# A graph network's middle and output stages: two operations of ScalarE moved or added

**Profiler page.** The page is one execution under the profiler, slowest core; times in us unless marked ns, Lnnn a source line. Parts: engine busy times, 40 slices in busy tenths (PEclk is TensorE's granted clock), DMA queues, the critical chain, the costliest instruction groups (busy, mean ns, idle before and its releaser), DMA issues. The chain is left out here.

```text
span 3130.8 us, 65560 instructions
## 1 busy us (share of the span) xinstructions
PE 2128.5 (68%) x14712; PEld 1739.5 (56%) x14713; DVE 1981.0 (63%) x5172; ACT 1169.5 (37%) x3603; POOL 1925.3 (61%) x2138
## 2 busy tenths in 40 slices
PE   5566899974777777667667565566666666666750
PEld 3334799963666666555555443455555555555550
DVE  5555222234777777777777564577777777777767
ACT  1000355541444444444444432244444444434443
POOL 3600122237777777777777356777777777777726
PEclk6655899985666666666666576566666666666655
DMA  7789211124444444444444513444444444444442
GB/s 214 221 256 270 96 37 38 37 67 133 126 132 132 125 132 132 131 131 131 133 131 119 50 43 100 132 131 132 132 132 129 127 132 124 131 130 131 116 39 82
DMA packets 274897, 384.84 MB, mean 123 GB/s; under 512 B 120652, under 2 KB 206620, under 8 KB 274524
## 3 DMA queue, kind: packets, MB, share of 16 engines
q0 software_dynamic: 80768, 220.05, 25.1%
q1 hardware_dynamic: 144476, 163.04, 16.5%
q10 hardware_dynamic: 49536, 0.55, 0.9%
HBM read 360.42 MB, written 23.02 MB: 122 GB/s over the span
## 5 line engine op out<-in xcount | busy, mean ns | idle before, releaser
L1353 POOL DMA_INDIRECT wide<-kv,a_source x1664 | 1628.2, 978 | 513.3 <-issue 479.3
L1388 PE MATMUL psum<-wide,a_hot 128*128 128x136 f32 x3328 | 774.2, 401 | 138.3 <-DVE acc L1588 136.9
L1377 PE MATMUL psum<-wide,a_hot_t 128*128 x4992 | 648.9, 282 | 251.6 <-DVE a_product L1505 218.5
L1388 PEld LDWEIGHTS psum<-wide,a_hot 128*128 128x128 f32 x3328 | 661.5, 286 | 188.3 <-DVE acc L1588 119.7
L1377 PEld LDWEIGHTS psum<-wide,a_hot_t 128*128 128x128 bf16 x4992 | 518.2, 117 | 392.7 <-issue 309.6
L1588 DVE TENSOR_TENSOR acc<-acc,psum 128x136 f32 x1664 | 488.4, 294 | 263.7 <-issue 51.0
L1454 ACT ACTIVATE a_hot<-iota_n,a_spot 128x128 f32<-128x128 f32 x1664 | 526.6, 390 | 36.4 <-PE psum L1388 36.2
L1505 DVE TENSOR_TENSOR a_product<-psum,wide 128x512 f32<-128x512 f32 x416 | 286.9, 690 | 375.5 <-DMA wide<-kv,a_source 246.3
L1446 ACT ACTIVATE a_edge_q<-psum 128x16 f32<-128x16 f32 x416 | 76.6, 184 | 1128.5 <-PE psum L1388 1006.6
L1458 ACT ACTIVATE a_hot<-a_hot,ones 128x512 f32<-128x512 f32 x416 | 300.2, 722 | 13.6
L1508 DVE TENSOR_REDUCE a_score<-a_product 128x16 f32<-128x512 f32 x416 | 286.2, 688 | 14.2
(11 more groups left out here) (264 smaller groups left out, 2199.9 us busy)
## 6 DMA issues: line engine op xcount, KB each, us to landing
acc<-in_edge_attr SPq DMA_DIRECT2D x344, 192.0 KB, 3.4
a_place<-places SPq DMA_DIRECT2D x104, 512.0 KB, 3.8
wide<-kv,a_source POOLq DMA_INDIRECT x1664, 2.9
kv<-acc SPq DMA_DIRECT2D x49, 128.0 KB, 1.7
kv<-p_pairs SPq DMA_DIRECT2D x24, 256.0 KB, 2.1
c_node<-drec ACTq DMA_DIRECT2D x344, 1.5 KB
a_cut<-breaks SPq DMA_DIRECT2D x208, 8.1 KB
acc<-in_x SPq DMA_DIRECT2D x49, 64.0 KB, 1.8
```

The lines of the kernel that those rows point to most:

```text
L1353: pool.indirect_dma_start(out=ring[:, at.b, n, :], out_offset=None, in_=kv[:, :], in_offset=bass.IndirectOffsetOnAxis(ap=source[at.b][:, n ...
L1377: last = pe.matmul(query_out(q)[:, t, :], hot_t[:, b, q * QUAD + t, :], rows, start=(s == 0), stop=(s == SPLIT - 1), skip_group_check=True)
L1388: last = pe.matmul(sum_out(q, t), hot[q % 2][:, t, :], ring[:, (at.b + back) % 2, q * QUAD + t, LEAD:KV], start=True, stop=True, skip_grou ...
```

**Old kernel.**

| What | Value |
|---|---|
| median of three runs (lowest, highest) | 3131.45 us (3130.98, 3133.41) |
| profiled execution, its own time | 3133.3 us |
| its span | 3130.8 us |
| busy PE, DVE, ACT, POOL | 2128.5, 1981.0, 1169.5, 1925.3 us |
| one step of the stage between the layers, steady (GpSimd's low part to the next) | 4.50 us |
| GpSimd's four operations of such a step | 0.69, 0.87, 0.61, 0.73 us |
| VectorE's sum of messages and edge terms there (256 columns, GpSimd idle) | 0.43 us |
| ScalarE's maximum with zero there (256 columns) | 0.42 us |
| two steps of the output stage, steady | 5.38 us |
| GpSimd's three operations of an output step | 0.73, 0.62, 0.72 to 0.88 us |
| VectorE's `mean_values` there (256 columns), beside GpSimd or alone | 0.70 or 0.42 us |
| function table loads of ScalarE in the output stage | 1, of 1.283 us |

**Computes.**

```python
def _tconv(x, src, dst, ea, Wq, bq, Wk, bk, Wv, bv, We, Ws, bs):
    q, k, v = (x @ Wq + bq), (x @ Wk + bk), (x @ Wv + bv)      # each reshaped to (n, H, C)
    e = (ea @ We).reshape(-1, H, C)
    alpha = jnp.einsum('ehc,ehc->eh', q[dst], k[src] + e) / jnp.sqrt(jnp.float32(C))
    ...
    w = ex / (denom[dst] + 1e-16)
    msg = (v[src] + e) * w[:, :, None]
    return jax.ops.segment_sum(msg, dst, num_segments=n).reshape(n, D) + x @ Ws + bs

h = jax.nn.relu(_tconv(x, ...))        # layer 1
h = jax.nn.relu(_tconv(h, ...))        # layer 2
x = _layernorm(x + h, axis=-1)         # output
```

**Modification.** Between the layers, ScalarE's step now takes the middle part of the query of group g-3 before it raises the rows of group g+2, and not after. In the output stage ScalarE gets a new operation for each group, `raise_sums`, the maximum of the sums with zero in place, with a semaphore of its own; VectorE's `join` waits for that and is a plain addition. ScalarE raises group g+1 at the start of step g.

```diff
@@ project_stage, ScalarE
             def step(g, k, left):
                 copy_cols(g, k)
+                if not early(g, 2):
+                    split_mid(g - 3, 1 - k)
                 if left >= 2:
                     raise_rows(g + 2, k)
-                if not early(g, 2):
-                    split_mid(g - 3, 1 - k)
                 if not early(g, 0):
                     split_high(g - 1, 1 - k)
@@ output_stage, ScalarE
+            def raise_sums(g, k):
+                n = size(g)
+                act.wait_ge(summed, g + 1)
+                act.activation(merged(sums[k][:, 0:n, :]), merged(sums[k][:, 0:n, :]), ACT.Relu).then_inc(raised, 1)
...
             def step(g, k, left):
+                if left >= 1:
+                    raise_sums(g + 1, 1 - k)
                 if not early(g, 0):
                     norm(g - 1, 1 - k)
                 root(g, k)
 
+            raise_sums(0, 0)
             two_rolled(act, step)
@@ output_stage, VectorE
             def join(g, k):
                 n = size(g)
-                dve.wait_ge(summed, g + 1)
+                dve.wait_ge(raised, g + 1)
                 dve.wait_ge(back_in[k], turns(g, k, 16) + 16)
                 if not early(g, 1):
                     dve.wait_ge(normed, 2 * (g - 1))
-                dve.scalar_tensor_tensor(merged(res[k][:, 0:n, :]), merged(sums[k][:, 0:n, :]), 0.0, merged(back[k][:, 0:n, :]),
-                                         ALU.max, ALU.add).then_inc(joined, 1)
+                dve.tensor_tensor(merged(res[k][:, 0:n, :]), merged(sums[k][:, 0:n, :]), merged(back[k][:, 0:n, :]), ALU.add
+                                  ).then_inc(joined, 1)
```

More of the change, by code:

```diff
@@ L1914, in output_stage @@
         back_in, stored = ([c.enter_context(nc.semaphore(f"o_{n}{k}")) for k in (0, 1)] for n in ("back_in", "stored"))
-        (prepared, edged, based, valued, summed, joined, counted, meant, stdev, inverted, scaled, normed) = (
+        (prepared, edged, based, valued, summed, raised, joined, counted, meant, stdev, inverted, scaled, normed) = (
             c.enter_context(nc.semaphore(f"o_{n}")) for n in (
-                "prepared", "edged", "based", "valued", "summed", "joined", "counted", "meant", "stdev", "inverted", "scaled",
-                "normed"))
+                "prepared", "edged", "based", "valued", "summed", "raised", "joined", "counted", "meant", "stdev", "inverted",
+                "scaled", "normed"))
         block = c.enter_context(nc.Block())
```

**Estimate beforehand.** Between the layers a ring through three engines set the step, with TensorE and GpSimd limiting it afterwards; in the output stage VectorE was almost always busy. 3131.5 - 22 - 5 = about 3104 us, range 3092 to 3117.

**Outcome.** New time over old: 0.9909, so faster.

| | before | changed |
|---|---|---|
| median (lowest, highest) of four runs | 3132.07 us (3130.98, 3133.41) | 3104.96 us (3098.43, 3110.81) |
| ratio, 95% interval | | 0.9909, 0.9894 to 0.9924 |
| profiled execution, its span | 3130.8 us | 3108.8 us |
| stage between the layers, from the shares to the last low part | 1816.9 to 1925.6: 108.7 us | 1820.9 to 1902.8: 81.9 us |
| attention of layer 2, from there to the first operation of the output | 1131.4 us | 1132.3 us |

The kernel became 27.1 us faster by the medians. Between the two profiled executions the middle stage lost 26.8 us, its start came 4.0 us later, attention took 0.9 us more and the output 0.1 us less: together the 22.0 us by which the spans differ.

The account below looks back on a forecast made before the run.

Parts of the forecast that it names:

- The ring: Between the layers: the 4.50 us step loops through three engines; cutting it puts 28.8 us of GpSimd idle time on offer.
- The middle stage's size: Between the layers: 0.9 to 1.3 us saved on about 20 steps, 18 to 26 us, likeliest 22 us.
- TensorE would hold the step at 3.2 to 3.6 us: Between the layers: TensorE's work of 3.6 us a step at its mean clock keeps part of the idle time from coming.
- GpSimd's floor: Between the layers: GpSimd's least step, about 3.0 to 3.2 us if VectorE's sum now overlaps it.
- The output stage: VectorE's join, 810 ns, becomes a plain addition near 0.7 us: 0.1 to 0.35 us on 25 steps, about 5 us.
- The reload of ScalarE's function table: Output stage: two 1.28 us loads in each of 25 steps, about 40 us longer, whole about 3150 us; slower had 0.04.

Follow-up runs that it names:

- the first part alone: Against the kernel before, only ScalarE's middle part put ahead of raising rows between the layers, output stage as before: 3105.0 us, ratio 0.9905.

**Why the prediction was right in its time, and where two terms were wrong.**

The prediction was 3104 us and the time was 3104.96 us, but two errors of 5 us cancelled; that it came within 1 us is luck. What was right without luck is the mechanism of the middle stage. The main cause of the gain is one wait that was taken away: in the middle stage GpSimd stood idle before each low part until ScalarE had the middle part, 28.8 us in the 18 rolled steps, and with the new order 1.1 us; the stage fell from 108.7 to 81.9 us. With this part alone the kernel took 3105.0 us; with the output part alone it took 3132.91 us against 3130.72 us before, no difference beyond the scatter.

**The ring: right.** The prediction read that ScalarE held the middle part behind an operation that waited, through VectorE's sum, for GpSimd itself. The step of 4.50 us was therefore 2.99 us in which GpSimd went through its four operations and 1.51 us of waiting for a round trip that the data didn't need. When GpSimd's own order was changed instead, so that one operation of 0.87 us left the ring, the kernel took 3126.85 us against 3130.72 us and the step fell only to 4.25 us: the ring still set it, with TensorE idle 1.49 us in it.

**The middle stage's size: too small, 22 us forecast and 27 measured.** The failed step is that TensorE would hold the step at 3.2 to 3.6 us, because its work at the mean clock before came to 3.6 us a step. The granted clock rose from 0.77 to 0.94 of full speed over the stage, and to 1.00, its 2.4 GHz, in the steady part, where TensorE was busy 43.08 of 55 us after 49.73 of 70 us. Its work shrank to 3.0 us a step over the stage and 2.4 us in the steady part, and GpSimd became the limit at 3.11 us, inside the 3.0 to 3.2 us that the prediction had given as GpSimd's floor. The Trainium skill ("TensorE: Matmul & The Clock Gate", Part 1) says that activity releases the throttle; the trace agrees in direction, with the busier stage at the higher clock. No run held the clock at the lower of its two levels, 1.2 GHz, but the start of the stage tells what that would have cost. In the changed kernel, from 1826.45 to 1830.31 us, with a granted clock of 0.50, one group's matmuls took 3.86 us without a gap. An estimate from this is a step of at least 3.86 us, held by TensorE, and a gain near 12 us in 18 steps. By this estimate the higher clock was a condition for the full 27 us, and TensorE was rightly a term of the forecast.

**The clock didn't set the old step.** In the kernel before, the steps were 4.50 and 4.58 us in turn, whatever clock TensorE had. Of two neighbouring steps, the timeline of the kernel before has the first pair of TensorE's matmuls of 388 columns, at the slow and at the fast rate, and GpSimd's low parts:

```profile
1858.67 0.69 POOL L1769 TENSOR_TENSOR wide<-p_rest,wide 128x264 f32 x1 [1.59 <-ACT wide L1855]
...
1859.03 1.65 PE L857 MATMUL psum<-wall,p_col 128*128 128x388 f32 x2 [0.23 <-ACT p_col L1845]
...
1863.17 0.69 POOL L1769 TENSOR_TENSOR wide<-p_rest,wide 128x264 f32 x1 [1.51 <-ACT wide L1855]
...
1863.61 0.90 PE L857 MATMUL psum<-wall,p_col 128*128 128x388 f32 x2 [0.40 <-ACT p_col L1845]
...
1867.76 0.69 POOL L1769 TENSOR_TENSOR wide<-p_rest,wide 128x264 f32 x1 [1.59 <-ACT wide L1855]
```

The step from 1858.67 is 4.50 us with the pair at 1.65 us and a granted clock of 0.58, the next 4.59 us with the pair at 0.90 us and a clock of 1.00. The step from 1849.59 is 4.51 us at 1.00. So a faster clock alone shortened nothing while the ring was there.

**The output stage: 5 us forecast, nothing measured.** The failed step is that a plain addition would be cheaper for VectorE than the fused maximum and addition: forecast near 0.7 us beside GpSimd, measured 831 ns against 832 ns before. The forecast's figure was that of `mean_values`, which meets GpSimd's operations at another moment of the step. Both forms take the same time, alone as well. In the last groups of the kernel before, where GpSimd had finished, the fused form took 0.42 us:

```profile
3124.64 0.42 DVE L2018 SCALAR_TENSOR_TENSOR o_res<-o_sums,o_back 128x256 f32<-128x256 f32 x1
```

and the plain form took 0.41 us once GpSimd's addition of the skip term was left out, which shortened the output stage by 11.4 us. So the maximum was never what cost time. In the changed kernel's timeline the join starts while GpSimd's operation runs:

```profile
3060.65 0.88 POOL L1959 TENSOR_TENSOR o_edges<-o_edges,skip 128x256 f32<-128x256 f32 x1 [0.18 <-POOL o_edges L1695]
...
3060.95 0.87 DVE L2026 TENSOR_TENSOR o_res<-o_sums,o_back 128x256 f32<-128x256 f32 x1
```

GpSimd's operation ends at 3061.53, and the join, begun at 3060.95, ends 0.29 us after it, at 3061.82. Which of the two starts first matters. Near the end of the kernel before, the fused join began 0.06 us ahead of GpSimd's last, shorter sum with the skip term:

```profile
3122.64 0.43 DVE L2018 SCALAR_TENSOR_TENSOR o_res<-o_sums,o_back 128x256 f32<-128x256 f32 x1
3122.70 0.68 POOL L1959 TENSOR_TENSOR o_edges<-o_edges,skip 128x128 f32<-128x128 f32 x1
```

The join took 0.43 us, as if alone, and GpSimd paid: its operation took 0.68 us, where one of that shape took 0.45 us alone in the middle stage. The Trainium skill ("SBUF — State Buffer", Who interferes with whom) says that a VectorE instruction with two inputs in SBUF contends with a GpSimd instruction that reads SBUF, and that the order of issue decides which of them is blocked. The traces agree: 0.87 us for the join that started second, 0.43 us for the one that started first, 0.41 us without GpSimd's operation. Both forms of the join have two such inputs, so the change couldn't free it.

**The reload of ScalarE's function table: did not happen.** It was named as the strongest way to a slower kernel, about 40 us. Two loads of 1.28 us in 25 steps are 64 us of ScalarE's time; how much of that its idle time would have taken up, the prediction doesn't work out. The output stage of the changed kernel has one load, of 1.283 us, as before, though maximum with zero and square root alternate there. The Trainium skill ("ScalarE: Activation LUTs", Table sets) says that cheap functions, the maximum with zero among them, are in every set of functions that is loaded together; the one load of this stage agrees.

**What to carry to other kernels.**

An engine that works through its queue in order can close a ring with operations that need nothing of each other: look for an operation that is ready early but stands behind one that waits, and put it first. Before moving half of a fused operation elsewhere, compare its time alone with its time beside the neighbours: if the slow part is the neighbour, the shorter form is no faster. What TensorE's work will cost after a change depends on the clock that it gets then: here 3.6 us a step at the mean clock before became 3.0 us, and at the lower level it would have been near 3.9 us, an estimate from the one group that ran there.

**What the runs showed of the hardware.**

A VectorE operation with two operands in SBUF took about twice as long when it started while GpSimd was at work: the sum in the middle stage 0.43 us with GpSimd idle and 0.82 us so, the join 0.41 and 0.87 us, and `mean_values` 0.42 and up to 0.95 us. Where VectorE started first it kept its time and GpSimd paid: in the changed kernel `mean_values` began at 1858.44 and took 0.41 us, and GpSimd's sum with the skip term, begun at 1858.55, took 0.89 us, from 0.72 us alone; its edge terms took 0.80 us beside VectorE and 0.61 us alone. Such overlap is free only for an engine that doesn't set the step, and it took back 0.58 us of the 0.87 us that left the ring when GpSimd's order was changed. Executions of one kernel on this core differed by 6 to 15 us (3089.1 to 3095.4 us with the output's skip term left out, 3097.3 to 3112.6 us with the first part alone); several runs of each are needed to see a change of 5 us.
